# Cross-attention and quantized feed-forward: values behind the next slot's scores, x turned at the slot's end

## The edit

From slot 5 on, TensorE's order within a slot becomes: scores, values and denominators of slot s - 1, first half of the output projection, transpose of the maxima, its second half, query projection with the subtraction of the maxima inside, keys and values, and x of slot s + 6 at the end. The transposed maxima go to bank PJ, keys and values to DEN, x to OX. VectorE reduces the denominators right behind the split of the maxima (from slot 5 on), then does the rest of attention_out, and adds the first sum behind that; it splits x at the slot's end. ScalarE takes x at the slot's end.

```diff
--- before.py
+++ after.py
@@ -734,13 +734,13 @@
 
             def turn_max(s):
                 pe.wait_ge(part_out, (s + 1) * (HG + 1))
-                if s >= 2:
+                if 2 <= s < 5:
                     pe.wait_ge(den_step, (s - 2) * 4 + 1)
                 elif s == 0:
                     pe.wait_ge(q_lo_out, 1)
-                if s == 8:
-                    pe.wait_ge(w_step, 1)
-                nc.tensor.transpose(DEN[:, 0:P], part[:].rearrange("p h r j -> p (h r j)"), ident[:])\
+                elif s == 5:
+                    pe.wait_ge(v_out, s + 2)
+                nc.tensor.transpose((DEN if s < 5 else PJ)[:, 0:P], part[:].rearrange("p h r j -> p (h r j)"), ident[:])\
                     .then_inc(max_turned, 1)
 
             def take_max(s):
@@ -755,6 +755,8 @@
                 four = s % 4
                 pe.wait_ge(v_out, s + 1)
                 pe.wait_ge(probs_out, s * HG + HG)
+                if s == 7:
+                    pe.wait_ge(w_step, 1)
                 if s > 0:
                     pe.wait_ge(den_step, s * 4)
                 else:
@@ -762,7 +764,11 @@
                 for hl in range(HG):
                     nc.tensor.matmul(PV[hl * DH:(hl + 1) * DH, :], v_sb[0:SK, four, hl * DH:(hl + 1) * DH],
                                      probs[0:SK, hl, :], start=True, stop=True, tile_position=(0, hl * DH))
-                pe.wait_ge(m_out, min(s + 2, NS))
+                if s < 4:
+                    pe.wait_ge(m_out, s + 2)
+                else:
+                    pe.wait_ge(m_out, s + 1)
+                    pe.wait_ge(v_out, min(s + 3, NS))
                 for hl in range(HG):
                     mm_ = nc.tensor.matmul(DEN[hl * DH:(hl + 1) * DH, :], ones[0:SK, 0:DH],
                                            probs[0:SK, hl, :], start=True, stop=True, tile_position=(0, hl * DH))
@@ -823,31 +829,33 @@
             def slot(s):
                 t = s - 5 if s < 31 else 27
                 head_scores(s)
-                if s + 5 < NS:
-                    if s == 5:
-                        pe.wait_ge(v_out, s + 2)
-                    turn_x(s + 5, PJ)
-                pe.wait_ge(v_out, min(s + 2, NS))
-                if s == 31:
-                    pe.wait_ge(x1_out, 27)
-                project_o(t, OX)
-                turn_max(s)
+                if s == 5:
+                    turn_x(10, OX)
                 value_product(s - 1)
                 if s + 5 < NS:
                     pe.wait_ge(xn_lo_out, s + 6)
+                else:
+                    pe.wait_ge(x1_out, t)
+                project_o(t, OX, 0, 6)
+                turn_max(s)
+                project_o(t, OX, 6)
                 if s < NS - 1:
+                    pe.wait_ge(m_out, s + 1)
                     project_q(s + 1, PJ, 0, 1)
                 take_max(s)
                 if s < NS - 1:
                     project_q(s + 1, PJ, 1, 3)
+                pe.wait_ge(den_step, (s - 1) * 4 + 1)
+                if s + 2 < NS:
+                    project_kv(s + 2, DEN)
                 if s == 7:
 
                     pe.wait_ge(w_abs_out, CHUNKS)
-                    pe.wait_ge(den_step, (s - 1) * 4 + 1)
-                    nc.tensor.matmul(DEN[:, 0:CHUNKS], ones[:], w_sums[:], start=True, stop=True).then_inc(w_sum, 1)
-                if s + 2 < NS:
-                    pe.wait_ge(x1_out, s - 4)
-                    project_kv(s + 2, OX)
+                    pe.wait_ge(den_step, s * 4)
+                    nc.tensor.matmul(PV[:, 0:CHUNKS], ones[:], w_sums[:], start=True, stop=True).then_inc(w_sum, 1)
+                if s + 6 < NS:
+                    pe.wait_ge(x1_out, t + 1)
+                    turn_x(s + 6, OX)
                 if s == 30:
                     pe.wait_ge(x1_out, 26)
                     project_o(26, OX)
@@ -1032,8 +1040,8 @@
             projected_k(1, PV)
 
             def slot(s):
-                if s >= 5 and s + 5 < NS:
-                    turned_x(s + 5, PJ)
+                if s == 5:
+                    turned_x(10, OX)
                 if s == 0:
                     projected_q(1, OX)
                     turned_x(4, PJ)
@@ -1069,7 +1077,9 @@
                 if 1 <= s < 4:
                     high_wo(s)
                 if 5 <= s < NS - 2:
-                    projected_k(s + 2, OX)
+                    projected_k(s + 2, DEN)
+                if 5 <= s < NS - 6:
+                    turned_x(s + 6, OX)
                 if s >= 29:
                     rounded(Lin(s - 29), s - 29, (s - 29) % 2)
                     cast_xq(Lin(s - 29), s - 29, (s - 29) % 2)
@@ -1199,7 +1209,7 @@
 
             def split_max(s):
                 dve.wait_ge(max_turned, s + 1)
-                nc.vector.tensor_reduce(m_all[:], DEN[:, 0:P].rearrange("p (q t) -> p t q", t=32),
+                nc.vector.tensor_reduce(m_all[:], (DEN if s < 5 else PJ)[:, 0:P].rearrange("p (q t) -> p t q", t=32),
                                         AX_X, ALU.max).then_inc(m_out, 1)
                 dve.wait_ge(m_out, s + 1)
                 nc.vector.tensor_reduce(m_hi[:], m_all[:].unsqueeze(2), AX_X, ALU.max).then_inc(m_hi_out, 1)
@@ -1210,12 +1220,12 @@
                 nc.vector.scalar_tensor_tensor(out=mm[:], in0=m_all[:], scalar=is_low[:], in1=m_hi[:].bitcast(F32),
                                                op0=ALU.mult, op1=ALU.subtract).then_inc(m_lo_out, 1)
 
-            def attention_out(s):
-
-
+            def denominators(s):
                 dve.wait_ge(pv_done, s + 1)
                 nc.vector.tensor_reduce(rden16[:], DEN[:].rearrange("p (j r) -> p j r", r=32), AX_X, ALU.max,
                                         apply_transpose=True).then_inc(den_step, 1)
+
+            def attention_out(s):
                 dve.wait_ge(den_step, s * 4 + 1)
                 nc.vector.reciprocal(rden16[:], rden16[:]).then_inc(den_step, 1)
                 dve.wait_ge(den_step, s * 4 + 2)
@@ -1317,7 +1327,7 @@
             def sum_weights():
 
                 dve.wait_ge(w_sum, 1)
-                nc.vector.tensor_reduce(w_mean[:], DEN[:, 0:CHUNKS].rearrange("p (w n) -> p w n", w=3),
+                nc.vector.tensor_reduce(w_mean[:], PV[:, 0:CHUNKS].rearrange("p (w n) -> p w n", w=3),
                                         AX_X, ALU.add).then_inc(w_step, 1)
                 dve.wait_ge(w_step, 1)
                 nc.vector.tensor_scalar(w_mean[:], w_mean[:], 1.0 / (F * D), Q_EPS, ALU.mult, ALU.max)\
@@ -1328,16 +1338,19 @@
             def slot(s):
                 if s == 31:
                     first_sum(26, OX)
+                if s == 5:
+                    split_x(10, OX)
                 maxima(s)
-                if s >= 5 and s + 5 < NS:
-                    split_x(s + 5, PJ)
                 split_max(s)
+                if s >= 5:
+                    denominators(s - 1)
                 if s < 5:
                     split_x(s + 5, PJ)
                     split_q(s + 1, OX)
+                    denominators(s - 1)
+                attention_out(s - 1)
                 if s >= 5:
                     first_sum(s - 5 if s < 31 else 27, OX)
-                attention_out(s - 1)
                 if s >= 28:
                     norm2(Lin(s - 28), s - 28)
                     dve.wait_ge(ln2_step, (s - 28) * 2 + 1)
@@ -1351,9 +1364,11 @@
                 if s == 7:
                     sum_weights()
                 if s + 2 < NS:
-                    where = OX if s >= 5 else PJ
+                    where = DEN if s >= 5 else PJ
                     split_k(s + 2, where)
                     value_bias(s + 2, where)
+                if 5 <= s < NS - 6:
+                    split_x(s + 6, OX)
 
             first_slot()
             for s in range(1, NS):
@@ -1398,6 +1413,7 @@
                     .then_inc(y_out_s, 1)
 
 
+            denominators(NS - 1)
             attention_out(NS - 1)
             hidden(Lin(0), 0, 0, OX)
             hidden(Lin(0), 1, 0)
```

## The program it belongs to

```python
out = ctx @ Wo + bo                         # ctx: softmax(where(mask == 0, -1e20, q @ k.T)) @ v, by head
gate = silu(bitlinear(x, w_gate)); up = bitlinear(x, w_up)
ffn = bitlinear(gate * up, w_down)          # bitlinear: both operands quantized
x = x + xattn(layernorm(x), ctx_1024, ...)
x = x + ffn(layernorm(x))
```

## Baseline

| | before |
|---|---|
| median of 3 runs | 736.4 us (736.31 to 736.74) |
| the profiled execution | 737.18 us, span 735.4 us |
| TensorE busy | 721.2 us (98%) |
| VectorE busy | 573.6 us (78%) |
| ScalarE busy | 488.4 us (66%) |
| GpSimd busy | 302.2 us (41%) |

### Its profile

One profiled execution on the slowest core, in us unless ns is written; L12 is line 12 of the kernel. 1 busy time (PEld: TensorE's weight loads), 2 busy tenths in 40 slices (PEclk: granted clock), 3 DMA queues, 4 the chain that ended last, 5 costly groups with the idle time before them and its releaser, 6 DMA issues.

```text
span 735.4 us, 13472 instructions
## 1 busy us (share of the span) xinstructions
PE 721.2 (98%) x4154; PEld 415.0 (56%) x4182; DVE 573.6 (78%) x1235; ACT 488.4 (66%) x680; POOL 302.2 (41%) x341
## 2 busy tenths in 40 slices
PE   8999999999999999999999999999999999999997
PEld 7666767676766667676656444444444444444443
DVE  7889787878777777867776688878888888888874
ACT  3597555565655555564654787888778877788773
POOL 4767555555545555523555133223322333223300
PEclk9999999999999999999999999999999999999999
DMA  9876635353443535256195565655546554555452
GB/s 312 298 267 227 211 116 171 103 170 133 139 135 124 177 95 171 90 177 234 60 330 178 123 136 130 136 150 145 137 120 154 147 143 118 141 150 143 129 104 76
DMA packets 126654, 115.84 MB, mean 158 GB/s; under 512 B 87955, under 2 KB 88979, under 8 KB 126607
## 3 DMA queue, kind: packets, MB, share of 16 engines
q1 hardware_dynamic: 126319, 115.24, 53.4%
q10 hardware_dynamic: 288, 0.00, 0.0%
HBM read 71.70 MB, written 23.07 MB: 129 GB/s over the span
## 4 chain that ended last, share of the span: by engine, by line
PE 84%; DVE 5%; issue 4%; ACT 4%; POOL 2%; POOLq 0%; DVEq 0%; ACTq 0%
PE bank L888 13%; PE bank L874 12%; PE bank L712 12%; PE bank L872 12%; PE bank L783 12%; PE bank L689 4%; PE bank L692 4%; PE bank L763 4%; PE bank L727 4%; PE bank L767 3%; PE bank L679 2%; PE bank L750 2%; ACT hid L1090 1%; ACT gate L1083 1%; PE bank L731 1%
## 5 line engine op out<-in xcount | busy, mean ns | idle before, releaser
L874 PE MATMUL bank<-w_tern,xq_b 128*128 128x512 bf16 x512 | 194.0, 379 | 1.6 <-issue 0.8
L872 PE MATMUL bank<-w_tern,xq_b 128*128 128x512 bf16 x497 | 188.4, 379 | 2.2 <-DVE hid L1368 2.2
L989 ACT ACTIVATE probs<-bank 128x512 f32<-128x512 f32 x128 | 66.1, 603 | 99.9 <-PE bank L750 99.9
L888 PE MATMUL bank<-w_tern,hid_t 128*128 128x512 bf16 x499 | 128.1, 379 | 0.7
L1083 ACT ACTIVATE gate<-bank,s_gu 128x512 f32<-128x512 f32 x128 | 86.5, 678 | 54.0 <-PE bank L874 53.5
L1368 DVE TENSOR_TENSOR hid<-bank,gate 128x512 f32<-128x512 f32 x128 | 88.1, 688 | 38.1 <-ACT gate L1083 35.5
L575 POOL TENSOR_TENSOR ve<-mv,consts 128x1 f32<-128x1 f32 x32 | 6.1, 192 | 212.2 <-DVE mv L1243 212.2
L1371 DVE TENSOR_REDUCE hmax<-hid 128x1 f32<-128x512 f32 x128 | 87.8, 686 | 4.4
L872 PEld LDWEIGHTS bank<-w_tern,xq_b 128*128 128x128 bf16 x512 | 50.0, 98 | 69.3 <-issue 11.8
L1090 ACT ACTIVATE hid<-hid,consts,hq 128x1024 f32<-128x1024 f32 x62 | 76.6, 1235 | 13.8 <-DVE hq L1385 13.8
L1194 DVE TRANSPOSE_TENSOR_REDUCE part<-bank 128x16 f32<-128x512 f32 x128 | 80.2, 685 | 6.4 <-PE bank L731 6.4
(11 more groups left out here) (113 smaller groups left out, 1282.9 us busy)
## 6 DMA issues: line engine op xcount, KB each, us to landing
w_abs<-in_w_all SPq DMA_DIRECT2D x24, 512.0 KB, 5.3
w_raw<-in_w_all SPq DMA_DIRECT2D x24, 512.0 KB, 5.3
x_in<-in_x SPq DMA_DIRECT2D x32, 256.0 KB, 3.6
x_res<-in_x SPq DMA_DIRECT2D x32, 256.0 KB, 3.6
x_d<-x SPq DMA_DIRECT2D x32, 256.0 KB, 2.2
xl<-x_d SPq DMA_DIRECT2D x32, 256.0 KB, 2.7
x_b<-x_d SPq DMA_DIRECT2D x32, 256.0 KB, 3.2
out_y<-y_out SPq DMA_DIRECT2D x32, 256.0 KB, 2.0
```

The source lines that it names most:

```text
L872: nc.tensor.matmul(gates[:], xq_b[:, four, c, :], w_tern[:, unit_place(u), c, :], start=(c == 0), stop=(c == KC - 1))
L874: mm_ = nc.tensor.matmul(ups[:], xq_b[:, four, c, :], w_tern[:, unit_place(FU + u), c, :], start=(c == 0), stop=(c == KC - 1))
L888: mm_ = nc.tensor.matmul(YB[two][:], hid_t[:, four, quarter * KC + c, :], w_tern[:, unit_place(2 * FU + quarter), c, :], start=(quarter == ...
```

## Expected

The prediction took TensorE alone to bound slots 5 to 31. Gains of 1.8 to 2.6 us less about 1.1 us lost in slot 31 gave net 0.7 to 1.5 us faster: 735.3 us, range 732.5 to 737.7.

## Timing with the edit

New time over old: 1.0033, so close to no change.

The changed kernel takes 738.76 us (738.19 to 739.88, 9 runs) against 736.48 us (736.2 to 737.4, 9 runs) for the kernel before: ratio 1.0033, 95% interval 1.0024 to 1.0042. It is 2.3 us slower. The profiled execution took 738.6 us with a span of 736.8 us.

The account below looks back on a forecast made before the run.

Parts of the forecast that it names:

- That TensorE bounds the slots, and reordering wins what it loses between groups: Slots 5 to 31: TensorE alone is the bound; less lost between groups saves 0.07 to 0.1 us per slot, 26 times.
- That new waits are just avoided: Slots: the transpose of the maxima needs about 3.1 us after the scores, and 3.3 us of other work covers it.
- That slot 31 pays about 1.1 us: Slot 31: gate starts about 4.35 us after the transpose instead of 3.63; with a later transpose about 1.1 us lost.
- The other term: Slot 31: the transpose of the maxima comes 0.4 us later, part of the about 1.1 us lost.
- The way named to the other side: Maxima, delayed behind the split of x, reach their transpose 0.15 us late in some 21 slots: 738.5 us; slower given 0.18.

Follow-up runs that it names:

- with the sum earlier: The changed kernel with only the first sum ahead of attention_out in slots 30 and 31, weight loads as changed: 737.17 us, ratio 1.0008 to the kernel before.

## Review

### Why the prediction was wrong in its sign and right about the slots

The forecast was 735.3 us (732.5 to 737.7), 1.1 us faster: 1.8 to 2.6 us won in the slots, less about 1.1 us lost in the last one. Measured were 738.76 us, 2.3 us slower.

**The main cause.** The change made the slots 3.6 us shorter, but the feed-forward net cannot start its first matmuls, those of the gate, before its first quantized tile (xq_b) has come through a DMA transpose. That transfer stood in a full DMA queue behind four weight loads of 512 KB each, and landed at 382.4 us both before and after. TensorE waited 4.80 us for it, then worked at half clock for 3.41 us, and the kernel took 738.76 us instead of 736.48. With these loads issued behind the transpose, and nothing else changed, the changed kernel took 733.92 us: 4.8 us less, and 2.5 us less than the kernel before. The same move in the kernel before changed nothing (736.49 against 736.37 us).

**That TensorE bounds the slots, and reordering wins what it loses between groups: right, and too small.** The forecast was 0.07 to 0.1 us per slot, 1.8 to 2.6 us in all. A slot went from 11.83 to 11.68 us, 0.15 us, in slots 6 to 25: 3.0 us in 20 slots. Slots 27 to 29 went from about 11.56 to 11.24 us and slot 30 from 12.60 to 12.27, 1.3 us in four: there the kernel before also lost about 0.1 us at the transpose of the maxima, behind an output projection alone; now values and denominators stand ahead of it as well. Slot 26 no longer turns an x tile (11.82 to 11.24 us), and slot 5 turns two. From the scores of slot 5 to those of slot 31 the sum is 307.93 us before and 304.35 after: 3.6 us won. The Trainium skill, "TensorEngine Tiling (Array Packing)", section Key Properties, says that changing the tiling mode drains TensorE; the traces agree in that the mask row takes 0.34 us ahead of another mode and four scores 0.23 ahead of the same one, and that the change has one such passage less per slot. No run here parts this share from that of the projections' first groups.

**That new waits are just avoided: right from slot 6 on, not in slot 5.** Slot 5 grew from 12.09 to 13.33 us. VectorE there splits x of tile 10 ahead of the maxima and starts them only 2.5 us after the mask row, and TensorE stands 0.64 us at their transpose. The timeline of the kernel after in slot 5:

```profile
67.53 0.61 PE L731 MATMUL bank<-ones_row,mask_rows 1*128 1x512 f32 x4
...
68.07 0.66 PE L679 MATMUL bank<-ident,x_in 128*128 128x128 f32 x4
...
69.39 0.69 DVE L1176 TENSOR_TENSOR xn_lo<-bank,xn_hi 128x512 fp32r<-128x512 f32 x1 [1.38 <-ACT xn_hi L962]
...
70.00 2.50 DVE L1204 TRANSPOSE_TENSOR_REDUCE part<-bank 128x16 f32<-128x512 f32 x4
...
72.53 0.22 DVE L1208 TENSOR_REDUCE part<-part 128x64 f32<-128x64 f32 x1
...
72.81 0.33 PE L743 MATMUL bank<-ident,part 128*128 128x128 f32 x1 [0.64 <-DVE part L1208]
```

The prediction did not look at slot 5, in which the order starts. Of the 1.2 us, 0.64 are this wait; most of the rest is the second x tile, which slot 26 no longer turns. Both lie within the 3.6 us named above.

**That slot 31 pays about 1.1 us, because the first sum (VectorE's addition of the projected attention to x) holds the bank that the first gate matmul needs: the mechanism exists, but another wait ended last.** This is the step that failed: it left out the wait for the transposed tile. The forecast put the gate 4.35 us after the transpose of the maxima. It came 7.59 us after it (375.55 to 383.14), though the first sum had ended at 380.78. With the weight loads out of the way it came 4.30 us after it (375.39 to 379.69), held by the first sum just as forecast, and with the sum put ahead of the scaling by the denominators (attention_out) as well it came 0.44 us after the subtraction of the maxima. The other term, the transpose of the maxima about 0.4 us later within slot 31, measured 0.41 us (4.09 to 4.50 us from the scores). What the prediction passed over was the row of the first gate matmul of before with its 0.78 us of "issue": TensorE was already waiting there, with the subtraction done, for something the profile did not name. It was xq_b, landed at 382.4 us. A wait that ends last in the old kernel sets the least time of the new one: whatever the slots gained was bound to be lost there unless the transfer moved with them.

**Why it did not move with them.** The transpose was issued 3.75 us earlier than before (373.30 against 377.05). The four loads ahead of it were issued only 1.07 us earlier (368.78 against 369.85), since SyncE waits in slot 30 for a first sum that VectorE now does behind attention_out. (Both differences hold the 0.7 us by which the profiled execution before ran late since slot 0; the 2.7 us between them do not.) So the transfer met a longer queue: 6.4 us to its first packet, against 3.9 before and 2.1 with the loads behind it. To this came a standstill: about 1.5 us in which packets of the transpose and of the next loads hardly moved. The Trainium skill, "DMA: Bandwidth & Descriptors", section Queues, rings and completion order, says that on each DMA engine descriptors are consumed in ring order; the trace agrees for this transfer, which was issued on the same queue as the loads and whose first packet came 6.4 us after its issue, against 2.1 us with the four loads behind it.

**The clock.** The idle time had a second price, which the forecast did not hold. From the first gate matmul to the end the changed kernel took 353.7 us, with half clock (1.2 GHz) for 3.41 us after 4.8 us of idle; with the loads moved it took 352.4 us at full clock (2.4 GHz) throughout, after 1.5 us of idle. That is 1.3 us. The kernel before, at full clock there, took 352.5 us. That the clock is the whole of the 1.3 us is not shown; runs of one kernel with different mean clocks point the same way: the kernel before took 737.02 to 737.14 us in the five runs with a mean granted clock of 0.998 and 736.01 to 736.48 in the thirteen with 1.000. The changed kernel was at 0.998 in four of its nine runs (738.19 to 738.6 us), at 0.995 in the median one and at 0.993 in four (739.26 to 739.88), never at 1.000; so five of the nine lost more clock than the profiled one, and where is not known. So the account of the changed kernel against that with the loads moved is 3.3 us of gate start (383.14 against 379.69, less the 0.16 us by which its slots ran later), 1.3 us behind it, together 4.6 of the measured 4.8 us. Against the profiled execution of the kernel before it is 0.24 us of gate start and 1.2 us behind it; another 0.7 us of the 2.3 do not show there, as this execution had itself lost them to half clock in slot 0.

**The way named to the other side, maxima 0.15 us late in each slot, 738.5 us: the time is near, the cause is not.** No slot from 6 on waits for the maxima; each is 0.15 us shorter.

### What to carry to other kernels

When a stage gets shorter, look at what its successor waits for first, and when that arrives in the old trace: if it arrives last already, the gain ends there. If it comes by DMA, look at what is issued ahead of it on the same queue; here putting the bulk loads behind the transpose made no later matmul wait for them in the profile, and putting the small urgent transfer first turned a loss of 2.3 us into a gain of 2.5 us. A waiting time of under a microsecond before the first instruction of a stage, marked "issue", deserves the same look as a long one.

### What was not expected of the hardware

- In four of the six profiled executions the DMA engines nearly stood still for about 1.5 us while the transpose was in flight: packets of 4, 256 or 4096 bytes took 1.1 to 1.9 us in the changed kernel (from 380.2 us) and with the sum earlier (from 378.6), and of 4 and 256 bytes up to 1.7 us with the loads moved (from 375.2) and up to 1.4 us with the loads moved and the sum earlier (from 374.9); in both kernels with the old order of the slots it did not occur (the 512 packets all started within 1.0 us). Loads behind the transpose are not its cause alone, as they followed it in all six. What it is stays open.
- Half clock after the idle time at the handover lasted 3.41 us in the changed kernel and 6.83 us with the sum earlier, although the idle time there was shorter (3.4 against 4.8 us). It began at 382.8 us in the one, as TensorE loaded its first gate weights and 0.4 us before the first matmul, and at 379.8 us in the other, 1.6 us before it. The profiled execution of the kernel before had one such spell of 3.41 us in slot 0, which took 10.63 us there and 9.31 in the five other executions; hence the 0.7 us between its slot 31 and that of the kernel before with the loads moved (scores at 375.18 and 374.46 us), while their medians agree.
- Cutting the gate's wait by 0.84 us in the kernel before (1.28 to 0.44 us from the subtraction) left its median where it was, and moving it by 1.75 us in the changed one won 0.9 us. A part goes in waits that then come up behind the gate: 0.4 us for the probabilities and 0.2 for the attention output in the first, 0.35 us ahead of the values in the second. What takes the rest is not known.
